# Causal attention in a decoder kernel: first-pass scores of four heads by key tile, second-pass mask applied by GpSimd, values two steps behind

## The chip, the core and the metric

The kernel runs on one core of a Trainium2 chip as one program. Its time is the device time of one execution in microseconds. The engines are TensorE (PE; PEld is its weight loads), VectorE (DVE), ScalarE (ACT), GpSimd (POOL) and SyncE (SP). Each has its own instruction stream and runs it in order; semaphores order the streams. Matmuls write PSUM, which has eight banks of 512 fp32 columns on 128 partitions.

## What is computed

A decoder of two layers on 1024 tokens of 128 features with a context of 6404 rows. In order: a small windowed attention, a cross attention, a mixing layer, a causal self-attention, a second cross attention and a mixture of eight experts, each behind a layer norm. The change touches only the causal self-attention:

```python
def _L1_attn_ref(X, q_proj, k_proj, v_proj, o_proj):   # 1024 tokens, 16 heads of 8
    q = jnp.einsum('hkd,bsd->bhsk', q_w, X)
    ...
    scores = jnp.einsum('bhqk,bhsk->bhqs', q, k) * scale
    scores = jnp.where(causal, scores, -jnp.inf)
    attn = jax.nn.softmax(scores, axis=-1)
    attn_out = jnp.einsum('bhqs,bhsk->bhqk', attn, v)
    return jnp.einsum('hdv,bhsv->bsd', o_w, attn_out)
```

## The kernel before, in words

The heads are four groups of four. A *lot* is one group `g` and one half `h` of the queries (512 queries); there are eight, in the order (0,0) (1,0) (0,1) (1,1) (2,1) (3,1) (2,0) (3,0), called lots 0 to 7 here. Every lot goes through two passes.

The *first pass* finds each query's largest score. Scores lie with queries on partitions. One *item* (`ITEMS`, line 1058) is one query tile `t` of 128, one head `i` and one half `c` of the keys: PE puts the mask on the diagonal tile with a matmul of an identity with `MASKN` (L1128), adds the scores (L1130, 128 to 512 columns), and DVE reduces them to one maximum a query in `MXC` (L1225). That makes 16 items for a lot with h = 0 and 32 for one with h = 1. For h = 1 DVE joins two maxima (L1211). POOL then splits the lot's maxima into a high and a low fp16 part in `MXP` by four small operations (L1242 to L1252). A *turn* item turns them with four matmuls (L1121), and DVE adds them to the queries `QS` (L1222), so that the second pass's scores come out with the maximum taken off. The turn of a lot stands `TURN_AFTER` = 6 items into the next lot's items, so that rows go on meanwhile.

The *second pass* works in 48 steps `STEPS2`, one lot and one key tile `k` each (4 steps for h = 0, 8 for h = 1). Scores lie with keys on partitions. In a step PE makes the scores of heads 0 and 1 (`scores(n, 0)`, banks 0 and 1), then of heads 2 and 3 (banks 2 and 3). A step is `width` columns for each head: 512, and 512, 384, 256, 128 on the four diagonal steps that end every lot. On those the mask comes from two matmuls of 128 columns a pair (L1144) ahead of the scores (L1147). ACT takes the exponential of a pair into `PB` (L1197), which holds three steps. `values(n)` (L1160) multiplies the probabilities with the values into bank 6, four heads side by side in strips of 32 columns. ACT keeps bank 6 at the end of a lot (L1188).

The order on PE is written out (lines 1165 to 1181). First `AHEAD` items run with seven PSUM banks, then PE waits until DVE has used them all. Then each step runs: `scores(n, 0)`, half of the step's first-pass items, `scores(n, 1)`, the other half, `values(n - 1)`. From then on, first-pass items share three banks (4, 5, 7); an item waits until DVE has reduced the one three places before it. `plan()` shares the items out to steps: it gives each step enough so that a lot's turn comes two steps before its first step. Before the change 33 items run ahead and the steps get 167: 79 items are done by the end of step 7 (steps 0 to 7 are lots 0 and 1), all by the end of step 40.

PE is in order, so a first-pass item that waits for a bank holds the next scores, and with them ACT.

Of the kernel before, what the change touches and what calls it, by code (L numbers as in the profile page):

```python
# [32 lines left out]
MAX_UNIT = 1024.0  # L33

# [10 lines left out]
def decoder_kernel(nc, a, out):  # L45


    with ExitStack() as ctx:
# [886 lines left out]
        AT3 = work(22528, GROUPS - 1, TOKENS)  # L935
        AT = [AT3[:, g, :] for g in range(GROUPS - 1)] + [OT[:, :]]
        LOTS = 2 * GROUPS
        MXC = sb("MXC", [P, LOTS, HT, HPG, 2])
# [12 lines left out]
        def head_row_weights(pool):  # L951
# [8 lines left out]
            pool.memset(MXP[:, :, :], 0.0).then_inc(s_cmz, 1)  # L960

# [104 lines left out]
        N2 = len(STEPS2)  # L1066
        START2 = [STEPS2.index((lot, 0)) for lot in range(LOTS)]
# [7 lines left out]
        def row_width(t, c):  # L1075
            return min(HALF, (t + 1) * P - c * HALF)

        def item_work(item):
            return 0 if item[0] == "turn" else row_width(item[2], item[3]) + 64
# [27 lines left out]

        BANK = [((4, 5, 7, 0, 1, 2, 3)[j % 7] if j < AHEAD else (4, 5, 7)[j % 3]) for j in range(len(ITEMS))]
        USER_BEFORE = [max([m for m in range(j) if BANK[m] == BANK[j]], default=None) for j in range(len(ITEMS))]

        with nc.Block() as block:
            @block.tensor
            def _(pe):
                def pass1(j):
# [9 lines left out]
                    _, lot, t, c, i = item  # L1124
                    g, width, diagonal = LOT[lot][0], row_width(t, c), c == t // HT
                    if diagonal:

                        pe.matmul(PS[:, b, width - P:width], IDB[:, :], MASKN[:, :], start=True, stop=False,  # L1128
                                  skip_group_check=True)
                    pe.matmul(PS[:, b, 0:width], QS[:, g, t * P:(t + 1) * P],  # L1130
                              KZ[:, g * HPG + i, c * HALF:c * HALF + width], start=not diagonal, stop=True,
                              skip_group_check=True).then_inc(s_c1, 1)

                def scores(n, pair):
# [3 lines left out]
                    diagonal = k * P >= h * HALF  # L1138
# [29 lines left out]
                for n in range(N2):  # L1168
# [10 lines left out]
                    if n >= 1:  # L1179
                        values(n - 1)  # L1180
# [497 lines left out]
```

## Time and profile before

| | us |
|---|---|
| median of 3 runs | 784.51 |
| lowest and highest | 783.99, 786.72 |
| the profiled execution | 786.07 |
| its span from first to last instruction | 784.2 |

| engine | busy us | share of the span |
|---|---|---|
| PE | 664.7 | 85% |
| PEld | 507.1 | 65% |
| DVE | 608.8 | 78% |
| ACT | 431.9 | 55% |
| POOL | 133.1 | 17% |

The two-pass part of the causal attention runs from 311.1 to 455.7 us of the span. A matmul's recorded duration holds its way through the array, and successive ones overlap, so the time that a matmul takes from PE is read from the distance between starts, not from the mean duration. Idle time in a row of groups is that of the engine just ahead of them, with what ended it.

### The profile page before, as it was taken

The page shows a single profiled execution, that of the slowest core. Times are in us where ns is not written, and L with a number is a line of the kernel's source. Part 1 is how long each engine was busy: PE and PEld are TensorE (multiplying, and loading weights), DVE is VectorE, ACT ScalarE, POOL GpSimd, SP SyncE. Part 2 cuts the span into 40 slices and gives each one's busy share as a digit, 9 for nine tenths or more (in the row PEclk, how much of TensorE's full clock was granted, in tenths as well). Part 3 has the DMA queues.
Part 4 walks back from the last instruction along what each step waited for, and adds up shares of the span by engine and source line. Part 5 has one row for each costly group of instructions (what it writes and reads, how often), then busy time and mean ns, then how long its engine had stood idle before and what let it go on. Part 6 is the DMA issues. An engine that isn't in the chain of part 4 may idle for free. (4 is left out here: it accounts for less than half of the span.)

```text
span 784.2 us, 14188 instructions
## 1 busy us (share of the span) xinstructions
PE 664.7 (85%) x5452; PEld 507.1 (65%) x5452; DVE 608.8 (78%) x1274; ACT 431.9 (55%) x714; POOL 133.1 (17%) x130
## 2 busy tenths in 40 slices
PE   2686989999999266699999869899999996598983
PEld 1474879999989143333344346799999895465663
DVE  4865798888884859888776245988888857899997
ACT  1635777777764023146666625776767663266551
POOL 2671400000001610100001010000000006346541
PEclk9869999999999658899999988999999997799997
DMA  8100000000000000000000000000000002011000
GB/s 253 54 1 2 1 1 2 1 2 1 1 1 2 0 0 1 0 1 1 2 2 1 1 1 2 1 2 1 2 1 1 1 2 84 28 28 55 27 0 27
DMA packets 9365, 11.60 MB, mean 15 GB/s; under 512 B 972, under 2 KB 7256, under 8 KB 9304
## 3 DMA queue, kind: packets, MB, share of 16 engines
q1 hardware_dynamic: 9160, 10.78, 4.5%
q8 instruction: 39, 0.64, 0.3%
q14 instruction: 22, 0.18, 0.1%
q10 hardware_dynamic: 144, 0.01, 0.0%
HBM read 10.26 MB, written 0.52 MB: 14 GB/s over the span
## 5 line engine op out<-in xcount | busy, mean ns | idle before, releaser
L744 PE MATMUL PS<-VN,BIG 128*128 128x129 f32 x1600 | 203.4, 276 | 3.4 <-ACT BIG L780 3.4
L744 PEld LDWEIGHTS PS<-VN,BIG 128*128 128x128 f32 x1600 | 190.0, 191 | 7.9 <-ACT BIG L780 6.1
L786 ACT ACTIVATE BIG<-PS 128x512 f32<-128x512 f32 x208 | 122.1, 588 | 62.2 <-PE PS L733 58.7
L807 DVE TENSOR_TENSOR RM<-PS,RM 128x512 f32<-128x512 f32 x192 | 128.3, 679 | 30.2 <-ACT BIG L786 29.5
L780 ACT ACTIVATE BIG<-BIG 128x512 f32<-128x512 f32 x208 | 126.4, 618 | 20.8 <-DVE BIG L847 20.2
L847 DVE TENSOR_TENSOR BIG<-BIG,PS 128x512 f32<-128x512 f32 x200 | 131.3, 679 | 0.0
L1225 DVE TENSOR_REDUCE MXC<-PS 128x1 f32<-128x512 f32 (+3 forms) x192 | 95.3, 551 | 26.8 <-PE PS L1130 25.8
L731 PE MATMUL PS<-QH,CT 128*128 128x256 f16 (+1 forms) x408 | 112.9, 277 | 1.6 <-PEq L639 1.0
L732 PE MATMUL PS<-QL,CT 128*128 128x256 f16 (+1 forms) x408 | 112.8, 276 | 0.0
L1197 ACT ACTIVATE BIG<-PS 128x1024 f32<-128x1024 f32 (+3 forms) x96 | 74.5, 811 | 69.3 <-PE PS L1147 68.9
L733 PE MATMUL PS<-QH,CT 128*128 128x256 f16 (+1 forms) x408 | 112.7, 276 | 0.0
L1424 PE MATMUL PS<-BIG 128*128 128x128 f16 (+1 forms) x320 | 69.8, 256 | 11.4 <-DVE BIG L1595 8.5
L1425 PE MATMUL PS<-BIG 128*128 128x128 f16 (+1 forms) x320 | 69.8, 255 | 0.0
L1426 PE MATMUL PS<-BIG 128*128 128x128 f16 (+1 forms) x320 | 69.3, 255 | 0.0
L1499 ACT ACTIVATE BIG<-PS,BIG 128x512 f32<-128x512 f32 x64 | 42.6, 703 | 45.9 <-PE PS L1426 45.9
L192 POOL TENSOR_TENSOR RS<-VE,NEGHALF 128x4 f32<-128x4 f32 x20 | 20.5, 1024 | 261.2 <-DVE VE L155 261.2
L1130 PE MATMUL PS<-BIG 128*128 128x512 f16 (+3 forms) x192 | 55.4, 341 | 1.4 <-DVE BIG L1222 1.0
L220 PE MATMUL PS<-SQUARES,XN 128*128 128x128 f32 x48 | 14.5, 434 | 41.4 <-DVE XN L160 41.2
L1147 PE MATMUL PS<-BIG 128*128 128x512 f16 (+3 forms) x192 | 47.5, 332 | 0.0
L1424 PEld LDWEIGHTS PS<-BIG 128*128 128x128 f16 x320 | 32.0, 100 | 23.5 <-issue 7.9
L731 PEld LDWEIGHTS PS<-QH,CT 128*128 128x128 f16 (+1 forms) x408 | 40.4, 99 | 8.1 <-issue 2.0
L732 PEld LDWEIGHTS PS<-QL,CT 128*128 128x128 f16 (+1 forms) x408 | 40.3, 99 | 5.7
(223 smaller groups left out, 960.0 us busy)
## 6 DMA issues: line engine op xcount, KB each, us to landing
BIG<-in_L_ffn_W SPq DMA_DIRECT2D x16, 256.0 KB, 3.0
VN<-in_ctx SPq DMA_DIRECT2D x1, 3200.0 KB
SQUARES<-in_squares SPq DMA_DIRECT2D x1, 960.0 KB, 4.8
ROWS_ALL<-in_rows SPq DMA_DIRECT2D x1, 576.0 KB, 6.0
X<-in_x SPq DMA_DIRECT2D x1, 512.0 KB, 4.1
SQUARES<-in_squares SPq DMA_DIRECT2D x1, 512.0 KB, 4.9
out<-X SPq DMA_DIRECT2D x2, 256.0 KB, 2.4
BF_ALL<-in_bf_squares SPq DMA_DIRECT2D x1, 96.0 KB, 4.7
```

The costliest lines, as they stand in the source:

```text
L731: pe.matmul(o, CTH[:, keys], QH[:, qs], start=True, stop=False)
L732: pe.matmul(o, CTH[:, keys], QL[:, qs], start=False, stop=False)
L733: mm = pe.matmul(o, CTL[:, keys], QH[:, qs], start=False, stop=True)
L744: mm = pe.matmul(PS[:, OUT_BANK[c % 2], t * QW:t * QW + P + 1], slot(b)[:, k * QW + t * P:k * QW + (t + 1) * P], v, start=(j == 0 and k == ...
L780: act.activation(slot(b), slot(b), ACT.Exp).then_inc(s_pr, 1)
L786: act.activation(slot(b), score_bank(b), ACT.Copy).then_inc(s_scc, 1)
L807: dve.tensor_tensor(r, score_bank(b), r, ALU.max).then_inc(s_ring, 1)
L847: dve.tensor_tensor(s2, s2, m.unsqueeze(1).broadcast_to([P, 2, QW]), ALU.subtract).then_inc(s_sub, 1)
L1197: act.activation(PB[:, n % 3, 2 * pair:2 * pair + 2, 0:width], PS[:, 2 * pair:2 * pair + 2, 0:width], ACT.Exp, scale=float(HD) ** -0.5).th ...
L1225: dve.tensor_reduce(MXC[:, lot, t % HT, i:i + 1, c], PS[:, BANK[j], 0:row_width(t, c)], AX.X, ALU.max).then_inc(s_c1m, 1)
L1424: pe.matmul(o, high, rhs_high, start=start, stop=False)
L1425: pe.matmul(o, high, rhs_low, start=False, stop=False)
```

## The change

The first pass takes four heads at once: an item is now one query tile `t` and one key tile `k` with k <= t, 512 columns (4 heads of 128 keys) each, with the mask of 512 columns on the diagonal item. A lot has 10 items for h = 0 and 26 for h = 1. DVE reduces an item to four maxima, one for each head, into `MXC`, which has four homes in turn and is preset to a very low number by POOL (at an earlier stage of the kernel). The join becomes one reduce over key tiles for every lot. A turn stands 4 items into the next lot. The planner counts each item as one; 17 items run ahead, 56 are done by the end of step 7.

The second pass has no mask matmuls. On the 32 diagonal steps POOL sets the masked corner of the probabilities to zero by `affine_select` on 128 x (4 x 128) fp32 of `PB`, in an order worked out with its work on the maxima (`pool_order`). `values` runs two steps behind, waits for POOL on masked steps, and `PB` holds four steps. ACT keeps a lot after the next lot's second step instead of its first.

```diff
-        PB = work(16384, 3 * HPG, HALF).rearrange("p (s i) q -> p s i q", i=HPG)
+        PBS = 4
+        PB = work(16384, PBS * HPG, HALF).rearrange("p (s i) q -> p s i q", i=HPG)
...
-        MXC = sb("MXC", [P, LOTS, HT, HPG, 2])
+        MXC = sb("MXC", [P, 4, HT, HPG, TT])
...
             pool.memset(MXP[:, :, :], 0.0).then_inc(s_cmz, 1)
+            pool.memset(MXC[:, :, :, :, :], NO_SCORE).then_inc(s_cmz, 1)
...
-        TURN_AFTER = 6
-        WHILE_TURNED = 10
+        TURN_AFTER = 4
+        WHILE_TURNED = 2
...
-            rows_of_lot = [("rows", lot, t, c, i) for t in range(h * HT, (h + 1) * HT) for c in range(h + 1)
-                           for i in range(HPG)]
+            rows_of_lot = [("rows", lot, t, k) for t in range(h * HT, (h + 1) * HT) for k in range(t + 1)]
...
+        MASKED_STEPS = [n for n, (lot, k) in enumerate(STEPS2) if k >= LOT[lot][1] * HT]
...
+        def pool_order():
+
+            at = [-1 if LAST_ROW[lot] < AHEAD else next(n for n in range(N2) if LAST_ROW[lot] in WITH_STEP[n])
+                  for lot in range(LOTS)]
+            order = [(n + 0.5, "mask", n) for n in MASKED_STEPS] + [(n, "maxima", lot) for lot, n in enumerate(at)]
+            return [(what, which) for _, what, which in sorted(order)]
...
-                        pe.matmul(PS[:, b, width - P:width], IDB[:, :], MASKN[:, :], start=True, stop=False,
-                                  skip_group_check=True)
-                    pe.matmul(PS[:, b, 0:width], QS[:, g, t * P:(t + 1) * P],
-                              KZ[:, g * HPG + i, c * HALF:c * HALF + width], start=not diagonal, stop=True,
+                        pe.matmul(PS[:, b, :], IDB[:, :], MASKN[:, :].unsqueeze(1).broadcast_to([P, HPG, P]), start=True,
+                                  stop=False, skip_group_check=True)
+                    pe.matmul(PS[:, b, :], QS[:, g, t * P:(t + 1) * P],
+                              KZ[:, g * HPG:(g + 1) * HPG, k * P:(k + 1) * P], start=not diagonal, stop=True,
                               skip_group_check=True).then_inc(s_c1, 1)
...
-                    if diagonal:
-                        for a in range(2):
-                            pe.matmul(PS[:, b + a, 0:P], IDB[:, :], MASKT[:, :], start=True, stop=False,
-                                      skip_group_check=True)
...
-                    pe.wait_ge(s_c2e, 2 * (n + 1))
+                    if n in MASKED_STEPS:
+                        pe.wait_ge(s_c2k, MASKED_STEPS.index(n) + 1)
+                    else:
+                        pe.wait_ge(s_c2e, 2 * (n + 1))
...
-                    if n >= 1:
-                        values(n - 1)
+                    if n >= 2:
+                        values(n - 2)
+                values(N2 - 2)
                 values(N2 - 1)
...
-                    if k == 0 and lot >= 1:
+                    if k == 1 and lot >= 1:
                         keep(lot - 1)
...
-                    dve.tensor_tensor(MXL[:, :, :], MXC[:, lot, :, :, 0], MXC[:, lot, :, :, 1],
+                    dve.tensor_reduce(MXL[:, :, :], MXC[:, maxima_home(lot), :, :, 0:(LOT[lot][1] + 1) * HT], AX.X,
                                       ALU.max).then_inc(s_c1j, 1)
...
-                    dve.tensor_reduce(MXC[:, lot, t % HT, i:i + 1, c], PS[:, BANK[j], 0:row_width(t, c)], AX.X,
-                                      ALU.max).then_inc(s_c1m, 1)
+                    dve.tensor_reduce(MXC[:, maxima_home(lot), t % HT, :, k], PS[:, BANK[j], :].rearrange("p (i q) -> p i q", q=P),
+                                      AX.X, ALU.max).then_inc(s_c1m, 1)
...
+                def mask(n):
+                    pool.wait_ge(s_c2e, 2 * (n + 1))
+                    own = PB[:, n % PBS, :, 0:P]
+                    pool.affine_select(out=own, in_=own, pattern=[[0, HPG], [1, P]], compare_op=ALU.is_ge, fill=0.0,
+                                       base=0, channel_multiplier=-1).then_inc(s_c2k, 1)
+
+                for what, which in POOL_ORDER:
+                    if what == "mask":
+                        mask(which)
+                    else:
+                        maxima_into_parts(which)
```

## Rows read from the trace of the kernel before

**Rows 1.** The page's busy time of each engine, share of the span, instructions.

```profile
PE 664.7 (85%) x5452; PEld 507.1 (65%) x5452; DVE 608.8 (78%) x1274; ACT 431.9 (55%) x714; POOL 133.1 (17%) x130
```

**Rows 2.** Windows: stretch and length, busy us (instructions) by engine, granted clock, DMA.

```profile
311.10:325.80 14.70, 8.88 (x68) 5.80 (x68) 13.72 (x33) 0.00 (x0) 0.99 (x4) 0.85 0.01 2
325.80:355.30 29.50, 26.95 (x196) 11.79 (x197) 23.72 (x47) 11.78 (x17) 1.98 (x8) 0.90 0.00 1
355.30:438.70 83.40, 82.14 (x657) 34.08 (x654) 60.43 (x121) 54.47 (x69) 3.97 (x16) 1.00 0.01 1
438.70:455.70 17.00, 13.27 (x140) 5.51 (x138) 2.08 (x3) 11.85 (x19) 0.99 (x4) 1.00 0.01 2
```

**Rows 3.** Windows: the second pass of lots 2, 3, 4 and 5.

```profile
355.30:377.80 22.50, 21.94 (x171) 8.95 (x168) 18.18 (x36) 13.87 (x17) 0.99 (x4) 1.00 0.01 1
377.80:399.70 21.90, 21.49 (x168) 8.56 (x166) 17.51 (x34) 13.73 (x17) 0.99 (x4) 1.00 0.01 1
399.70:419.70 20.00, 19.85 (x164) 8.33 (x162) 13.89 (x29) 13.51 (x17) 0.99 (x4) 1.00 0.00 1
419.70:438.70 19.00, 18.87 (x162) 8.24 (x160) 10.85 (x22) 13.37 (x18) 1.00 (x4) 1.00 0.00 1
```

**Rows 4.** Timeline of PE in lot 5: start, us, operation, instructions merged.

```profile
423.82 0.60 PE L1147 MATMUL PS<-BIG 128*128 128x512 f16 x2
424.26 0.22 PE L1128 MATMUL PS<-BF_ALL 128*128 128x128 bf16 x1
...
424.54 0.22 PE L1128 MATMUL PS<-BF_ALL 128*128 128x128 bf16 x1
424.59 0.22 PE L1130 MATMUL PS<-BIG 128*128 128x128 f16 x1
...
425.70 1.07 PE L1160 MATMUL PS<-BIG 128*32 128x512 f32 x8
426.70 0.60 PE L1147 MATMUL PS<-BIG 128*128 128x512 f16 x2
```

**Rows 5.** Groups by line and form: busy us, mean ns, idle before and releaser.

```profile
L1144 PE MATMUL PS<-BF_ALL 128*128 128x128 bf16 x128 | 18.0, 224 | 3.9 <-DVE MXC L1225 3.3 <-ACT BIG L1197 0.5
L1222 DVE TENSOR_TENSOR BIG<-PS,BIG 128x512 f16<-128x512 f32 x8 | 5.5, 688 | 5.5 <-PE PS L1121 5.5
L1197 ACT ACTIVATE BIG<-PS 128x1024 f32<-128x1024 f32 x48 | 47.2, 1025 | 46.4 <-PE PS L1147 46.4
```

**Rows 6.** Timeline of DVE before step 0: merged reduces, idle before them.

```profile
311.52 8.14 DVE L1225 TENSOR_REDUCE MXC<-PS 128x1 f32<-128x128 f32 x22 [0.73 <-PE PS L1130]
320.15 0.69 DVE L1222 TENSOR_TENSOR BIG<-PS,BIG 128x512 f16<-128x512 f32 x1 [0.49 <-PE PS L1121]
320.75 4.99 DVE L1225 TENSOR_REDUCE MXC<-PS 128x1 f32<-128x256 f32 x10
```

**Rows 7.** Timeline of DVE elsewhere: two reduces that give several outputs.

```profile
663.55 0.21 DVE L1538 TENSOR_REDUCE BIG<-BIG 128x8 f32<-128x64 f32 x1
674.18 0.69 DVE L1556 TENSOR_REDUCE BIG<-BIG 128x64 f32<-128x512 f32 x1
```

**Rows 8.** Groups of POOL by form: the nearest to a select on 512 elements.

```profile
L279 POOL TENSOR_TENSOR BIG<-VN,BIG 128x512 f16<-128x512 f32 x12 | 14.6, 1249 | 8.6 <-ACT BIG L272 8.6
L959 POOL COPY SQUARES<-SQUARES 128x128 f32<-128x128 f32 x6 | 2.2, 417 | 0.1
L960 POOL MEMSET MXP<- 128x512 f16 x1 | 0.5, 532 | 0.0
```

**Rows 9.** Timeline of lots 6 and 7: the last turn, and the end.

```profile
440.54 0.25 POOL L1242 TENSOR_SCALAR MXN<-MXC 128x16 f32<-128x16 f32 x1 [13.74 <-DVE MXC L1225]
...
441.95 0.38 PE L1121 MATMUL PS<-IDH,MXP 128*128 128x128 f16 x4 [2.23 <-POOL MXP L1252]
...
443.27 1.51 ACT L1197 ACTIVATE BIG<-PS 128x768 f32<-128x768 f32 x2
...
453.57 0.66 ACT L1197 ACTIVATE BIG<-PS 128x256 f32<-128x256 f32 x2 [0.38 <-PE PS L1147]
...
454.77 0.60 ACT L1188 ACTIVATE OT<-PS 128x512 f32<-128x512 f32 x1 [0.55 <-PE PS L1160]
```

**Rows 10.** Windows: where the clock is low at the first steps.

```profile
324.60:331.50 6.90, 5.49 (x24) 2.52 (x24) 4.14 (x9) 1.57 (x2) 0.99 (x4) 0.51 0.00 0
```

More of the change, by code:

```diff
@@ L33 @@
 MAX_UNIT = 1024.0
+NO_SCORE = -3.0e38
 SQ = ["ident", "L0_attn_Wq", "L0_attn_Wk", "L0_attn_Wv", "blocks", "wfb_f", "wfb_r", "L0_attn_Wo", "L0_xattn_Wq",
@@ L931, in decoder_kernel @@
         VA = work(12288, TT, HEADS, STRIP)
[L932 removed]
+        PBS = 4
+        PB = work(16384, PBS * HPG, HALF).rearrange("p (s i) q -> p s i q", i=HPG)
         HEAD_ROWS = SQUARES[:, 1:9, :].rearrange("p (w g) d -> p w (g d)", w=2)
[L935 to L936 removed]
+        AT = [work(2048, TOKENS), work(3072, TOKENS), work(24576, TOKENS), OT[:, :]]
         LOTS = 2 * GROUPS
[L938 removed]
+        MXC = sb("MXC", [P, 4, HT, HPG, TT])
         MXN = sb("MXN", [P, HT, HPG])
@@ L1073, in columns, with maxima_home @@
             return first, HALF - first
-        def row_width(t, c):
-            return min(HALF, (t + 1) * P - c * HALF)
+        def maxima_home(lot):
+            half = LOT[lot][1]
+            return 2 * half + sum(LOT[m][1] == half for m in range(lot)) % 2
         def item_work(item):
-            return 0 if item[0] == "turn" else row_width(item[2], item[3]) + 64
+            return 0 if item[0] == "turn" else 1
         def plan():
@@ L1148, in scores @@
                                        QS[:, g, h * HALF + first:(h + 1) * HALF],
-                                       start=not diagonal, stop=True, skip_group_check=True)
+                                       start=True, stop=True)
                     mm.then_inc(s_c2, 1)
@@ L1215, in _ @@
                     for lot in range(LOTS):
-                        if LOT[lot][1] == 1 and j == LAST_ROW[lot] + 1:
+                        if j == min(LAST_ROW[lot] + 1, len(ITEMS) - 1):
                             join(lot)
@@ L1223, in _, with maxima_into_parts @@
                         continue
-                    _, lot, t, c, i = item
-                    dve.tensor_reduce(MXC[:, lot, t % HT, i:i + 1, c], PS[:, BANK[j], 0:row_width(t, c)], AX.X,
-                                      ALU.max).then_inc(s_c1m, 1)
+                    _, lot, t, k = item
+                    half = LOT[lot][1]
+                    if k == 0 and t == half * HT:
+                        dve.wait_ge(s_cmz, 2)
+                        before = [m for m in range(lot) if LOT[m][1] == half]
+                        if len(before) >= 2:
+                            dve.wait_ge(s_c1j, before[-2] + 1)
+                    dve.tensor_reduce(MXC[:, maxima_home(lot), t % HT, :, k], PS[:, BANK[j], :].rearrange("p (i q) -> p i q", q=P),
+                                      AX.X, ALU.max).then_inc(s_c1m, 1)
             @block.gpsimd
             def _(pool):
-                for lot, (g, h) in enumerate(LOT):
+                def maxima_into_parts(lot):
                     parts = MXP[:, :, :].rearrange("p t (i r) -> p t i r", r=STRIP)
                     high, low = (parts[:, :, :, MAX_ROWS.start + k] for k in range(2))
-                    pool.wait_ge(s_c1m, LAST_ROW[lot])
-                    if h == 1:
-                        pool.wait_ge(s_c1j, sum(x[1] for x in LOT[:lot + 1]))
-                        maxima = MXL[:, :, :]
-                    else:
-                        maxima = MXC[:, lot, :, :, 0]
+                    pool.wait_ge(s_c1j, lot + 1)
                     if lot >= 1:
                         pool.wait_ge(s_c1n, 2 * lot)
-                    pool.tensor_scalar(MXN[:, :, :], maxima, -1.0 / MAX_UNIT, None, ALU.mult).then_inc(s_c1k, 1)
+                    pool.tensor_scalar(MXN[:, :, :], MXL[:, :, :], -1.0 / MAX_UNIT, None, ALU.mult).then_inc(s_c1k, 1)
                     if lot >= 1:
                         pool.wait_ge(s_c1m, ITEMS.index(("turn", lot - 1)) + 1)
-                    else:
-                        pool.wait_ge(s_cmz, 1)
                     pool.wait_ge(s_c1k, 2 * lot + 1)
```

15 lines of the change are left out of this document (8 added, 7 removed).

## The prediction

> **What bounds the kernel now.** I went from the whole to the stage. The page's engine line [rows 1] has PE busiest and nothing near full, a mean over many stages, so it only says that the change has to be judged where it acts. The windows cut its stage, 311.1 to 455.7 us, into four stretches [rows 2], and each has another limit.
>
> Ahead of step 0 and in steps 0 to 7 (44.2 us together) DVE works 13.72 + 23.72 = 37.4 us. It is what the others wait for: PE feeds it item by item as banks come free. 6.8 us of the 44.2 are DVE's idle time, at the first item, at the turns (0.49 us at the first one [rows 6]) and where PE is away at values and scores.
>
> Lots 2 to 5 (83.4 us) are PE's. Busy time can't show that (a busy PE counts overlapping matmuls twice), so I count PE by the distance of starts [rows 4]: two matmuls of 512 columns take 0.44 us, so 0.43 ns a column; a mask of 128 takes 0.05 us; a step's values of 512 columns take 1.00 us, and by the same reading 0.77, 0.57 and 0.36 us for 384, 256 and 128. A lot with h = 1 has 13,312 score columns (5.55 us), 16 second-pass masks (0.85), values (5 x 1.00 + 1.70 = 6.70) and a turn (0.21). To that come the first-pass columns that the planner lays into its steps: 6.73, 6.40, 5.22 and 4.18 us. The sums are 20.0, 19.7, 18.5 and 17.5 us, beside 22.5, 21.9, 20.0 and 19.0 measured [rows 3]. So PE is at work for 75.7 of 83.4 us, and 2.5, 2.2, 1.5 and 1.5 us a lot are left over: most where DVE is busiest (18.18 us in lot 2), least where it has slack. Where DVE is busy, these are waits for a bank.
>
> The last stretch, lots 6 and 7 (17.0 us), has hardly any DVE work. It is a chain of scores, exponentials and values, with one halt: PE waits 2.23 us for POOL's parts of the last maxima before the last turn [rows 9].
>
> **The change part by part.** *First pass on PE.* 192 items with 73,728 score and 16,384 mask columns become 144 items with 144 x 512 = 73,728 and 32 x 512 = 16,384. The sum is the same, so PE gains nothing here. Only the share of the steps moves: in lots 2 to 5 it becomes 6.40, 6.40, 6.61 and 3.62 us, 0.5 us more than before.
>
> *First pass on DVE.* Two groups of merged reduces give its price [rows 6]: 22 with 6,144 columns take 8.14 us, ten with 4,096 take 4.99; so 0.094 us for each reduce and 0.99 ns a column, 0.60 us for 512. 48 reduces fewer save 48 x 0.094 = 4.5 us, of some 100 in the stage. Four outputs instead of one should cost nothing: 512 elements to 64 outputs take 0.69 us [rows 7], as long as the recorded 512 to one. The joins become eight reduces of 64 or 128 elements, near 0.21 us [rows 7], 0.25 with the wait for its own engine.
>
> *Ahead and steps 0 to 7.* 53 rows, 3 turns and 3 joins are now done here: 53 x 0.60 + 3 x 0.69 [rows 5] + 3 x 0.25 = 34.6 us of DVE. What idle time comes on top? As before, 6.8 us, is the upper end; and 0.5 us for the first item, since PE now streams 1,024 columns before DVE can start. The lower end is 4.0: each bank now holds 0.60 us of work where it often held 0.2 or 0.3, so three full banks (1.8 us) cover values and scores (1.4 us), and the 4 rows that run while a lot's maxima are split last 2.4 us instead of some 1.8. PE's clock is part of this: it was at 1.2 GHz (0.51 of full) from 324.6 to 331.5 [rows 10], after PE had stood through the wait ahead of step 0; that wait is now shorter, since DVE has two items behind the turn instead of ten, but I don't count on the clock staying up. So 38.6 to 41.9 us; I take 41.2, nearer to the idle time seen: **-3.0 us**, ends -5.6 and -2.3.
>
> *Second-pass masks.* 128 matmuls go, 0.05 us each. In lots 2 to 5 that is 4 x 0.85 = 3.4 us on the bound engine. With the first-pass shares above the sums become 18.9, 18.9, 19.1 and 16.1 = 72.9 us. The remainder: at 1.5 us a lot (lots 4 and 5 today) 78.9; by how busy DVE will be (16.5 us in lots 2 to 4, near lot 3's 17.5 of 21.9) 2.3, 2.3, 2.0 and 1.5 = 8.1, so 81.0. A row holds its bank from start to the end of its reduce, some 1.2 us, and the fourth row of a step is the one that waits, about 0.1 us; so I take 1.8 a lot, 80.1 us: **-3.3 us**, ends -4.5 and -2.4.
>
> *Select on POOL.* The trace has none. Its nearest rows [rows 8] are a memset of 512 (0.53 us, no input), a two-input operation on 512 (1.25) and a strided copy of 128 (0.417, so 1.67 for 512). I take 1.1, nearest to the two-input row since the select reads one input but makes an index. 32 of them are 35 us on an engine that is idle in this stage but for 7.9 us [rows 2]. Values two steps behind give each about 1.6 us even in the short steps; so where a lot follows, they are hidden and cost nothing. Behind a waiting POOL operation stand the next lot's maxima, for which the next turn waits; in lots 2 to 5 that is 4 x 1.1 + 1.3 of some 19 us.
>
> The Trainium skill speaks against this part. Its page "GPSIMD Engine Reference" (section 3.1, elementwise cycle accounting) gives a simple loop on 512 elements 769 ns, but some 12 cycles an element where the code branches on data. If the select is of that kind, it would be 512 x 12 / 1.2 GHz = 5.1 us by estimate; with that the stage would be POOL's and the time near 831 us. The rows of POOL's ordinary operations on 512 elements bear out the first figure, not the second; no row here shows a select.
>
> *ACT.* The same exponentials, 1.03 us for a pair [rows 5]. Keeping a lot after the second step instead of the first lets the next lot's first values wait for it.
>
> *Lots 6 and 7.* Gains: the last lot's one remaining row now stands earlier in step 40, so the halt at the turn shortens by some 0.6 us, join included; four steps paced by PE lose 0.21 us of masks each, 0.85. Losses: at the two places where a lot is kept, values wait for ACT, 0.4 us each; and the end. Today the last exponentials start at 453.57 and the stage ends 1.8 us later [rows 9]. After the change come the exponentials (0.66), two selects that queue up (those of the last two steps, 2.2), the last values (0.5) and the copy (0.60), less about 0.6 of overlap: 3.4, so 1.6 more. Sum -0.6 - 0.85 + 0.8 + 1.6 = **+1.0 us**; with a select of 0.53 us -0.3, with one of 1.67 +2.8.
>
> *Presetting MXC* (512 elements, 0.53 us as the memset [rows 8]) lies beside the first cross attention, where POOL has nothing due; uncovered it would cost that.
>
> Sum: -3.0 - 3.3 + 1.0 = -5.3 us. From the profiled execution, 786.07 us (span 784.2 and 1.8 around it), that gives 780.8. It lies 1.56 us above the median 784.51, so against the median I predict **779.2 us**.
>
> **The rivals.** *Nothing to speak of.* The columns of the first pass are the same, and DVE's saving is small. If every lot keeps lot 2's remainder of 2.5 us (full banks make PE wait as often), lots 2 to 5 take 82.9 us, -0.5; with -1.1 in the front, DVE's saving there eaten by idle time, and +1.0 at the end the time is 784.51 - 0.6 = 783.9. For it: three banks, as before. Against: lots 4 and 5 show 1.5 with variable items.
>
> *POOL becomes the bound, slower.* Lots 6 and 7 have eight selects and some 13 us for them; steps 0 to 7 have eight and three lots' maxima (3.9 us) in 29 us; lots 2 to 5 four and 1.3 us in 19.5 each. So the tail breaks first: all gains (6.3 us without the tail) are gone when 8c - 13 = 6.3, at c = 2.4 us a select. At c = 3 us it is 8 x 3 - 13 = 11 us late, and the time 784.51 - 6.3 + 11 = 789.2; beyond c = 3.2 the front breaks as well, and beyond 4.5 the middle. At c = 5 the three are 27, 15 and 7 us late and the time is 784.51 - 6.3 + 49 = 827; that has a chance of 0.06 of its own, the rest of the case 0.10. (The page named above is what speaks for it.) Against: no ordinary POOL row on 512 elements is over 1.67 us. For: none of them makes an index or selects.
>
> **How the numbers follow.** A measurement here can tell about 0.5% from no change, 3.9 us: faster is under 780.6, slower over 788.4. The forecast case has a chance of 0.62; its ends add up to 774.2 (-5.6, -4.5, -0.3) and 782.6 (-2.3, -2.4, +2.8), and about three quarters of it lie under 780.6. The even case has 0.22, nearly all of it "same". POOL as the bound has 0.16, nearly all of it "slower", with a long tail that the range leaves out. So faster 0.50, same 0.33, slower 0.17; range 775 to 787, which reaches over the even case and leaves out the POOL case and a little of the best.
>
> **What would show it.** In the profile of the changed kernel: reduces of 512 to 4 at the same 0.68 us recorded; step 0's first scores some 2 to 3 us sooner than 325.80, while each of lots 2 to 5 lasts 20 to 21 us except lot 5 near 18; a select near 1.1 us, and PE waiting on it only at the end. I am wrong if the select takes over 2 us or PE waits for it inside lots 2 to 5, if lots 2 to 5 stay over 82 us (the remainder grew), or if steps 0 to 7 aren't paced by DVE.

## The result, and the profile after

| | before | after |
|---|---|---|
| median of 4 runs, us | 784.56 | 775.02 |
| lowest and highest | 783.99, 786.72 | 773.49, 776.14 |
| the profiled execution (its span) | 786.07 (784.2) | 773.49 (771.8) |

The medians differ by 9.5 us. The ratio on record is 0.986, with a 95% interval of 0.9844 to 0.9876, a little more than the two medians give (0.988); either way the kernel is faster, by 1.2 to 1.6%. The forecast was 779.2 us, a gain of 5.3.

The two profiled executions differ by 12.6 us, more than the medians. Only 9.3 of that lies in the stage that was changed: it lasts 144.57 us before and 135.27 after, from its first matmul to the next stage's. The rest lies in stages with the same work, but for POOL's preset of MXC and the places of a few buffers. The stage itself starts at 311.1 us in the one profile and at 309.3 in the other, and between 309.1 and 312.7 over all profiles of this study. So below I compare stretches of the stage, and use whole times only for differences over some 2 us.

The windows of the four stretches after the change, to be read against [rows 2] (columns as there). From step 8 on, they begin with PE's first scores, those of [rows 2] and [rows 3] with the first exponentials, which come some 0.5 us later:

```profile
309.30:321.20 11.90, 7.36 (x28) 2.76 (x29) 10.65 (x18) 0.00 (x0) 0.99 (x4) 0.79 0.01 2
321.20:349.10 27.90, 24.59 (x132) 7.82 (x133) 24.37 (x41) 11.58 (x17) 6.58 (x16) 0.90 0.00 1
349.10:426.90 77.80, 77.80 (x509) 25.50 (x510) 60.05 (x98) 53.34 (x68) 13.70 (x33) 1.00 0.00 1
426.90:444.60 17.70, 13.06 (x119) 4.13 (x118) 1.60 (x3) 11.65 (x19) 6.20 (x13) 1.00 0.00 0
```

And lots 2 to 5, against [rows 3]:

```profile
349.10:369.30 20.20, 20.20 (x131) 6.70 (x132) 17.04 (x28) 13.34 (x17) 3.42 (x9) 1.00 0.00 1
369.30:389.40 20.10, 20.10 (x131) 6.62 (x130) 17.03 (x28) 13.33 (x17) 3.32 (x9) 1.00 0.00 1
389.40:409.80 20.40, 20.40 (x133) 6.75 (x133) 16.48 (x27) 13.33 (x17) 3.62 (x9) 1.00 0.00 1
409.80:426.90 17.10, 17.10 (x118) 5.43 (x119) 9.50 (x15) 13.33 (x17) 3.34 (x9) 1.00 0.00 1
```

Each lot is 1.7 to 2.4 us shorter except lot 4 (0.4 longer, since it now has more of the first pass beside it). PE's busy time equals the stretch; before, 1.3 us were missing. That is too coarse to see what went. (It never exceeds the stretch. The prediction says that it counts overlapping matmuls twice; it does not, but the modelled ends hide waits.) In the table below, stretches run between first exponentials of steps, and every one is split the same way for all kernels:

| us | ahead, steps 0 to 7 | lots 2 to 5 | lots 6 and 7 | stage |
|---|---|---|---|---|
| before | 44.23 | 83.33 | 17.01 | 144.57 |
| after | 40.37 | 77.77 | 17.13 | 135.27 |
| first_pass_alone | 41.28 | 81.66 | 18.22 | 141.17 |
| second_pass_alone | 42.79 | 79.73 | 18.20 | 140.72 |
| two_behind_alone | 44.03 | 82.89 | 17.97 | 144.90 |
| matmul_masks | 41.60 | 81.44 | 18.49 | 141.53 |
| one_behind | 40.07 | 80.84 | 17.34 | 138.25 |
| select_four_times | 40.39 | 87.10 | 31.11 | 158.60 |
| two_more_reduces | 40.38 | 78.42 | 17.71 | 136.50 |
| four_more_reduces | 40.37 | 79.22 | 17.67 | 137.27 |
| no_first_masks | 39.44 | 74.99 | 16.92 | 131.35 |
| no_first_masks_later_turn | 39.44 | 74.99 | 15.33 | 129.76 |

So the change gains 3.86 us in front (forecast 3.0), 5.56 in lots 2 to 5 (forecast 3.3, ends 2.4 and 4.5), and loses 0.12 at the end (forecast 1.0). The largest miss is in lots 2 to 5. Two groups give the new prices, of the reduce (L1244) and the select (L1269):

```profile
L1244 DVE TENSOR_REDUCE MXC<-PS 128x4 f32<-128x512 f32 x144 | 90.4, 684 | 21.1 <-PE PS L1144 20.9
L1269 POOL TENSOR_SCALAR_AFFINE_SELECT BIG<-BIG 128x512 f32<-128x512 f32 x32 | 20.2, 635 | 34.1 <-ACT BIG L1210 34.1
```

**PE's time in lots 2 to 5, booked (the ledger, as it is called below).** A matmul of 512 columns starts 0.216 us before the next one where nothing holds it, one of 384 0.163, of 256 0.109, of 128 0.056. For every matmul of the stretch I took the distance to the next start and booked what lies over that under what follows: a wait if a first-pass item follows, "way to values" if the first values of a step follow. The distances between the matmuls of a step's values are booked whole as values.

| us in lots 2 to 5 | before | after | first_pass_alone | second_pass_alone | one_behind | four_more_reduces | no_first_masks |
|---|---|---|---|---|---|---|---|
| scores of the second pass | 22.53 | 22.53 | 22.53 | 22.53 | 22.53 | 22.53 | 22.53 |
| their masks | 3.70 | 0 | 3.70 | 0 | 0 | 0 | 0 |
| values | 26.83 | 26.83 | 26.82 | 26.83 | 26.83 | 26.83 | 26.83 |
| first-pass items with their masks | 23.06 | 23.32 | 23.32 | 23.06 | 23.32 | 23.32 | 19.44 |
| turns | 0.90 | 0.90 | 0.90 | 0.90 | 0.90 | 0.90 | 0.90 |
| way to values | 3.01 | 3.04 | 3.04 | 3.03 | 5.92 | 3.05 | 3.14 |
| waits ahead of first-pass items | 3.06 | 0.81 | 0.80 | 3.10 | 0.81 | 2.23 | 1.61 |
| other | 0.30 | 0.34 | 0.54 | 0.34 | 0.54 | 0.35 | 0.55 |

From before to after, the masks give 3.70 and the waits 2.25, and the larger share of the first pass takes 0.26 back; 5.69 in sum, beside 5.56 measured. The way to values is 0.094 us a step on the mean of the 32 steps, before and after. In the timeline of PE before, a wait is seen where the distance is longer than the columns: 359.00 to 359.54 is 0.54 us for 384 columns (0.163), though only 0.21 of it is listed as idle, since the modelled end of a matmul hides the rest.

```profile
358.94 0.23 PE L1128 MATMUL PS<-BF_ALL 128*128 128x128 bf16 x1
359.00 0.33 PE L1130 MATMUL PS<-BIG 128*128 128x384 f16 x1
359.54 0.23 PE L1128 MATMUL PS<-BF_ALL 128*128 128x128 bf16 x1 [0.21 <-DVE MXC L1225]
359.60 0.33 PE L1130 MATMUL PS<-BIG 128*128 128x384 f16 x1
```

The same place of a step after the change. From 353.04 to 353.67, two rows take 0.63 us instead of 0.43: 0.09 of wait for the second, and 0.09 on the way to values.

```profile
352.18 0.59 PE L1144 MATMUL PS<-BIG 128*128 128x512 f16 x2
352.61 0.59 PE L1156 MATMUL PS<-BIG 128*128 128x512 f16 x2
353.04 0.69 PE L1144 MATMUL PS<-BIG 128*128 128x512 f16 x2
353.67 0.42 PE L1172 MATMUL PS<-BIG 128*32 128x128 f32 x8
```

### The profile page after: what moved, and what is told of

It reads as the page before. It is cut to its first block and busy times, and to the rows that moved or that the text cites. A ratio compares the mean times of both kernels' runs of the same rounds, so it can differ in the third digit from the quotient of the medians.

```text
span 771.8 us, 13642 instructions
## 1 busy us (share of the span) xinstructions
PE 653.2 (85%) x5180; PEld 489.1 (63%) x5180; DVE 604.8 (78%) x1230; ACT 429.6 (56%) x714; POOL 153.1 (20%) x163
## 5 line engine op out<-in xcount | busy, mean ns | idle before, releaser
L732 PE MATMUL PS<-QH,CT 128*128 128x256 f16 (+1 forms) x408 | 111.3, 273 | 1.6 <-PEq L640 1.0
L734 PE MATMUL PS<-QH,CT 128*128 128x256 f16 (+1 forms) x408 | 111.2, 273 | 0.0
L733 PE MATMUL PS<-QL,CT 128*128 128x256 f16 (+1 forms) x408 | 111.2, 273 | 0.0
L1244 DVE TENSOR_REDUCE MXC<-PS 128x4 f32<-128x512 f32 x144 | 90.4, 684 | 21.1 <-PE PS L1144 20.9
L1448 PE MATMUL PS<-BIG 128*128 128x128 f16 (+1 forms) x320 | 70.5, 258 | 10.8 <-DVE BIG L1619 8.5
L1449 PE MATMUL PS<-BIG 128*128 128x128 f16 (+1 forms) x320 | 70.6, 257 | 0.0
L1450 PE MATMUL PS<-BIG 128*128 128x128 f16 (+1 forms) x320 | 70.0, 257 | 0.0
L1144 PE MATMUL PS<-BIG 128*128 128x512 f16 x144 | 50.5, 403 | 1.9 <-DVE MXC L1244 1.8
L1156 PE MATMUL PS<-BIG 128*128 128x512 f16 (+3 forms) x192 | 46.5, 334 | 2.6 <-DVE MXC L1244 1.3
```

Source lines behind the costliest of these rows:

```text
L732: pe.matmul(o, CTH[:, keys], QH[:, qs], start=True, stop=False)
L733: pe.matmul(o, CTH[:, keys], QL[:, qs], start=False, stop=False)
L734: mm = pe.matmul(o, CTL[:, keys], QH[:, qs], start=False, stop=True)
L1244: dve.tensor_reduce(MXC[:, maxima_home(lot), t % HT, :, k], PS[:, BANK[j], :].rearrange("p (i q) -> p i q", q=P), AX.X, ALU.max).then_inc( ...
L1448: pe.matmul(o, high, rhs_high, start=start, stop=False)
L1449: pe.matmul(o, high, rhs_low, start=False, stop=False)
```

## The experiments

The expectations name theories in capitals. EQUAL ITEMS, also EQUAL SIZES: it is that all items have the same size which lets PE wait less for banks. MASK MATMULS: taking the second-pass masks off PE is worth more than their 0.05 us each. TWO BEHIND: running the values later gains by itself. DVE LOAD: PE waits less because DVE has less to do. Whole times are medians, with the ratio to the kernel before and its 95% interval. The kernel before ran again beside each series and took 786.05 us beside the first four kernels and 786.06 beside the next four; the expected whole times start from the medians of the first table, where it took 784.56, and are that much low. So the theories are judged by the stretches.

### The two halves of the change, each alone

first_pass_alone is the changed kernel with the second pass put back; second_pass_alone is the kernel before with the new second pass.

```diff
 first_pass_alone, from the changed kernel
-                    if n in MASKED_STEPS:
-                        pe.wait_ge(s_c2k, MASKED_STEPS.index(n) + 1)
-                    else:
-                        pe.wait_ge(s_c2e, 2 * (n + 1))
+                    pe.wait_ge(s_c2e, 2 * (n + 1))
...
+                        for a in range(2):
+                            pe.matmul(PS[:, b + a, 0:P], IDB[:, :], MASKT[:, :], start=True, stop=False,
+                                      skip_group_check=True)
...
-                    if n >= 2:
-                        values(n - 2)
-                values(N2 - 2)
+                    if n >= 1:
+                        values(n - 1)
...
-                    if k == 1 and lot >= 1:
+                    if k == 0 and lot >= 1:
```

> The changed first pass alone (items of four heads by key tile, joins, turn 4 items in); the second pass as before, with its mask matmuls and values one step behind. Lots 2 to 5 (first exponentials of step 8 to those of step 40) took 83.3 us before and 77.8 us with the whole change; PE's counted work there would be 72.9 + 3.4 = 76.3 us. Theory EQUAL ITEMS (items of one size end PE's waits for banks): the remainder falls to the 4.9 us of the changed kernel, so 81.2 us; the time about 778.5 us. Theory MASK MATMULS (the second-pass masks cost PE far more than 0.05 us each, as they stand ahead of scores that wait for ACT): the remainder stays, 83 to 84 us, the time about 781. Theory TWO BEHIND (values two steps behind take waits out of PE): as MASK MATMULS. All: steps ahead and 0 to 7 shorter by 3 to 4 us.

Measured: 782.29 us, 0.995 (0.9928 to 0.9972). Lots 2 to 5 take 81.66 us. The waits are those of the whole change (0.80 us), with the old masks and the old order of values. The front gains 2.95 us (3 to 4 expected), and the end takes 1.21 us more, which no theory had. Its windows have nearly the same DVE work as after, and each lot is longer by some 0.9 us, the price of 16 masks:

```profile
349.90:370.90 21.00, 21.00 (x147) 7.55 (x146) 17.18 (x29) 13.58 (x17) 0.99 (x4) 1.00 0.00 1
370.90:392.00 21.10, 21.10 (x147) 7.59 (x148) 17.27 (x29) 13.58 (x17) 1.00 (x4) 1.00 0.00 1
```

second_pass_alone:

```diff
-        PB = work(16384, 3 * HPG, HALF).rearrange("p (s i) q -> p s i q", i=HPG)
+        PBS = 4
+        PB = work(16384, PBS * HPG, HALF).rearrange("p (s i) q -> p s i q", i=HPG)
...
-                        for a in range(2):
-                            pe.matmul(PS[:, b + a, 0:P], IDB[:, :], MASKT[:, :], start=True, stop=False,
-                                      skip_group_check=True)
...
-                    pe.wait_ge(s_c2e, 2 * (n + 1))
+                    if n in MASKED_STEPS:
+                        pe.wait_ge(s_c2k, MASKED_STEPS.index(n) + 1)
+                    else:
+                        pe.wait_ge(s_c2e, 2 * (n + 1))
...
-                    if n >= 1:
-                        values(n - 1)
+                    if n >= 2:
+                        values(n - 2)
...
+                    pool.affine_select(out=own, in_=own, pattern=[[0, HPG], [1, P]], compare_op=ALU.is_ge, fill=0.0,
+                                       base=0, channel_multiplier=-1).then_inc(s_c2k, 1)
...
```

> The changed second pass alone (select on POOL, no mask matmuls, values two behind, four steps of probabilities); the first pass as before. EQUAL ITEMS: lots 2 to 5 lose the 64 mask matmuls and nothing else, 83.3 - 3.4 = 79.9 us; ahead and steps 0 to 7 are DVE's and change by less than 1 us; the time about 781 us. MASK MATMULS: 78 us in lots 2 to 5, the time about 779. TWO BEHIND: the same 78 us.

Measured: 782.86 us, 0.9954 (0.9934 to 0.9975). Lots 2 to 5 take 79.73 us, 3.60 less than before, which is the 3.70 of the masks; the waits stay at 3.10. The front gains 1.44 us where less than 1 was expected, and the end loses 1.19. What follows: in lots 2 to 5 the two halves act on two different terms and add up (1.67 + 3.60 = 5.27 of 5.56). MASK MATMULS has fallen.

### The rest of the second pass without the select

two_behind_alone is the kernel before with four steps of probabilities and the values two steps behind; matmul_masks is the changed kernel with the masks back on PE and no select.

```diff
 two_behind_alone, from the kernel before
...
-                    if n >= 1:
-                        values(n - 1)
+                    if n >= 2:
+                        values(n - 2)
+                values(N2 - 2)
...
```

> Only values two steps behind, with four steps of probabilities and a lot kept after the next lot's second step; both passes' masks and the first pass as before. EQUAL ITEMS and MASK MATMULS: lots 2 to 5 stay within 0.5 us of 83.3; the time within 1 us of the kernel before, or up to 1 us over it at the end of the stage. TWO BEHIND: lots 2 to 5 shorter by 2 us, the time about 782.5.

```diff
 matmul_masks, from the changed kernel
-            order = [(n + 0.5, "mask", n) for n in MASKED_STEPS] + [(n, "maxima", lot) for lot, n in enumerate(at)]
+            order = [(n, "maxima", lot) for lot, n in enumerate(at)]
...
+                        for a in range(2):
+                            pe.matmul(PS[:, b + a, 0:P], IDB[:, :], MASKT[:, :], start=True, stop=False,
+                                      skip_group_check=True)
...
```

> The changed kernel with the second-pass mask matmuls put back in place of the select; values stay two behind. EQUAL ITEMS: lots 2 to 5 are 77.8 + 3.4 = 81.2 us (64 matmuls at 0.053 us), the time about 779 us. MASK MATMULS: 83 us or more, the time about 781.

Measured: two_behind_alone 786.17 us, 0.9994 (0.998 to 1.0008); lots 2 to 5 82.89 us, 0.44 less, all of it in waits ahead of first-pass items, and 0.96 more at the end. matmul_masks 781.95 us, 0.9936 (0.9917 to 0.9954); lots 2 to 5 81.44 us, so the select is worth 3.67 us there, again the price of the masks. With the changed items it leaves the waits as they are (0.8 us here and in first_pass_alone), and no run shows the 2 us of the theory: TWO BEHIND has fallen.

### The values one step behind, the select kept

```diff
-                    if n >= 2:
-                        values(n - 2)
-                values(N2 - 2)
+                    if n >= 1:
+                        values(n - 1)
...
-                    if k == 1 and lot >= 1:
+                    if k == 0 and lot >= 1:
```

> The changed kernel with values one step behind again, so that on masked steps they wait for POOL. A select takes 0.63 us; after the exponentials that it needs, PE has 0.33 to 0.43 us of scores and 0.2 to 0.4 us of first-pass work before the values. EQUAL ITEMS: a wait of 0.1 to 0.3 us on each masked step, lots 2 to 5 at 79 to 81 us instead of 77.8, steps 41 to 47 longer by 1 to 2 us, the time 777 to 779. TWO BEHIND: lots 2 to 5 over 82.

Measured: 777.42 us, 0.9895 (0.9868 to 0.9922). Lots 2 to 5 take 3.07 us more than after, and 2.88 of that is on the way to values, where PE waits for the select: 0.18 us on each of 16 masked steps. This is what the second step of delay hides. The end takes only 0.21 us more, where 1 to 2 were expected.

### A select that takes four times as long

```diff
-                        pe.wait_ge(s_c2k, MASKED_STEPS.index(n) + 1)
+                        pe.wait_ge(s_c2k, 4 * MASKED_STEPS.index(n) + 4)
...
-                    pool.affine_select(out=own, in_=own, pattern=[[0, HPG], [1, P]], compare_op=ALU.is_ge, fill=0.0,
-                                       base=0, channel_multiplier=-1).then_inc(s_c2k, 1)
+                    for again in range(4):
+                        pool.wait_ge(s_c2k, 4 * MASKED_STEPS.index(n) + again)
+                        pool.affine_select(out=own, in_=own, pattern=[[0, HPG], [1, P]], compare_op=ALU.is_ge, fill=0.0,
+                                           base=0, channel_multiplier=-1).then_inc(s_c2k, 1)
```

> The changed kernel with every select done four times over on the same data (the result is the same), one after the other, some 2.9 us a masked step with the waits between. It tests the rival of a slow select and its order of breaking. If the working of the prediction is right: lots 6 and 7 have 8 x 2.9 = 23 us of selects for some 13 us, so they end about 10 us later; steps 0 to 7 have 23 + 4 us in 27 us, up to 2 us later; lots 2 to 5 have 4 x 2.9 + 1.3 = 13 of 20 us a lot and don't change. The time 785 to 788. If POOL's work is on PE's path everywhere (values wait for each select): 32 x 2.2 = 70 us more, 845.

Measured: 803.64 us, 1.0229 (1.0203 to 1.0255). The expected 785 to 788 us are missed by far: the front is unchanged, lots 2 to 5 take 9.3 us more, which was not expected, and the end takes 14.0 more instead of 10. The timeline has 24 selects in one block of the end that take 17.10 us, so 2.85 us for a masked step, and shows the first of lot 2's:

```profile
366.12 0.25 POOL L1256 TENSOR_SCALAR MXN<-MXL 128x16 f32<-128x16 f32 x1 [10.01 <-DVE MXL L1224]
...
367.28 10.66 POOL L1271 TENSOR_SCALAR_AFFINE_SELECT BIG<-BIG 128x512 f32<-128x512 f32 x15
...
370.08 1.06 PE L1172 MATMUL PS<-BIG 128*32 128x512 f32 x8 [0.67 <-POOL BIG L1271]
...
372.96 0.85 PE L1172 MATMUL PS<-BIG 128*32 128x384 f32 x8 [1.26 <-POOL BIG L1271]
...
451.45 17.10 POOL L1271 TENSOR_SCALAR_AFFINE_SELECT BIG<-BIG 128x512 f32<-128x512 f32 x24
```

The waits of the stretch of lots 2 to 5 (engine, line, waited for; sum, times, longest):

```profile
PE PS L1172 <- POOL BIG L1271: 8.4, 11, 1.3
```

POOL has idle time in every lot (10.01 us ahead of the maxima at 366.12) and is still the bound: a lot's four selects come together, on its last four steps, which are the short ones, and each is due two steps later. The first of them started at 367.28, as soon as POOL had split the maxima, and PE stood for it until 370.08 and for the next until 372.96. The order on POOL has a part in this: step 12's exponentials were done at 365.07, but the maxima stand ahead of that select, and they waited for DVE until 366.12. So the first select started 2.2 us later than its data allowed. How much of the 9.3 us is the order's and how much the burst's was not tried.

### DVE loaded again

Two or four more reduces a lot on DVE, from data at rest to a place that nobody reads. The items stay as after the change.

```diff
+                    if j >= 56 and j % 13 == 0:
+                        dve.tensor_reduce(UNREAD[:, (j - 56) // 13:(j - 56) // 13 + 1],
+                                          VA[:, 0, :, :].rearrange("p h s -> p (h s)"), AX.X, ALU.max)
```

(four_more_reduces has 7 in place of 13.)

> The changed kernel with two more DVE reduces (512 SBUF elements into an unread place, holding no bank) among the 26 or 27 items of each of lots 2 to 4, one in lot 5, so that DVE is as busy there as it was before in lot 2 (17.0 + 1.2 = 18.2 us). In lots 2 to 5 the remainder over PE's counted work fell from 2.5, 2.2, 1.5, 1.5 us to 1.3, 1.3, 1.3, 1.0. Theory EQUAL SIZES (the even size of items ends the waits for banks): lots 2 to 4 stay at 20.2, 20.2, 20.4 within 0.3 us each. Theory DVE LOAD (what fell is DVE's work a lot): the remainder returns to lot 2's 2.5, lots 2 to 4 at 21.2 to 21.6 us.

> The same with four more reduces a lot in lots 2 to 4 and two in lot 5: DVE's work in lots 2 to 4 is 17.0 + 2.5 = 19.5 us, over PE's counted 18.9. EQUAL SIZES: DVE is now the bound, a lot lasts DVE's work and little more, 20.2 to 20.9 us. DVE LOAD: 22 us or more in lots 2 to 4, since waits for banks add to DVE's work.

Measured, in one run each: 779.23 and 780.77 us, beside 785.85 for the kernel before. Windows of lots 2 to 4 with two more, then of lots 2 and 3 with four more:

```profile
351.40:371.60 20.20, 20.20 (x131) 6.67 (x130) 17.98 (x30) 13.34 (x17) 3.38 (x9) 1.00 0.00 1
371.60:391.80 20.20, 20.20 (x131) 6.67 (x130) 17.98 (x30) 13.34 (x17) 3.38 (x9) 1.00 0.01 2
391.80:412.70 20.90, 20.50 (x132) 6.70 (x131) 17.57 (x29) 13.33 (x17) 3.55 (x9) 1.00 0.00 1
```

```profile
352.20:373.20 21.00, 20.44 (x131) 6.58 (x132) 19.07 (x32) 13.46 (x17) 3.37 (x9) 1.00 0.00 1
373.20:393.70 20.50, 20.34 (x131) 6.60 (x132) 18.98 (x32) 13.46 (x17) 3.42 (x9) 1.00 0.01 2
```

With 17.98 us of DVE work lots 2 and 3 are as long as after (20.20 and 20.19 us, beside 20.16), and PE waits 0.31 us in each. Before, lot 2 had 18.18 us of such work and 1.36 of waits, lot 3 17.51 and 1.03 [rows 3]. With 19.07 us lot 2's waits are 1.09, still under the 1.36. One point doesn't fit: lot 4 with two more has only 17.57 us of work and waits 0.84 us.

The trace shows why. In lot 4 an extra reduce stands right ahead of the reduce of a step's first row. The fourth row takes the bank of that first row, which now comes free one reduce later, and waits 0.57 us where it waited for nothing after the change:

```profile
395.24 2.48 DVE L1245 TENSOR_REDUCE MXC<-PS 128x4 f32<-128x512 f32 x4 [0.23 <-PE PS L1145]
397.64 0.67 DVE L1248 TENSOR_REDUCE UNREAD<-BIG 128x1 f32<-128x512 f32 x1
398.23 2.47 DVE L1245 TENSOR_REDUCE MXC<-PS 128x4 f32<-128x512 f32 x4
...
398.97 0.39 PE L1145 MATMUL PS<-BIG 128*128 128x512 f16 x1 [0.40 <-DVE MXC L1245]
```

In lots 2 and 3 the extra reduces stand behind a step's first row or in steps of two or three rows, and cost next to nothing. (In four_more_reduces an extra reduce ahead of a step's first row costs 0.57 us in lot 2 and nothing in lot 3.) So DVE LOAD, by which DVE's work in a lot sets the waits, has fallen: at 17.5 to 18.2 us of work the waits are 0.31 to 0.84 us with the changed items, and 1.03 and 1.36 with the old ones. What DVE has to do just ahead of the reduce that frees the bank matters too.

EQUAL SIZES is not shown by itself. No run separates the equal size from what came with it: fewer items (90 in lots 2 to 5, 114 before), at most four in a step (up to seven before), and each filling its bank. The trace of the kernel before speaks for it in so far: a step of lot 3 that has four items of 512 columns has 0.09 us of wait, as after the change, while the step ahead of it, with one item of 512 and four of 384, has waits of 0.32 and 0.24. From 384.47 to 385.09, two rows take 0.62 us, as in the lines of the changed kernel above:

```profile
384.47 0.69 PE L1130 MATMUL PS<-BIG 128*128 128x512 f16 x2
385.09 1.06 PE L1160 MATMUL PS<-BIG 128*32 128x512 f32 x8
```

### The first pass without its masks

The maximum is then taken over the whole diagonal tile, also over keys that are masked later. It is taken off all scores of a query alike, so that the softmax is the same but for rounding.

```diff
-                    if diagonal:
-
-                        pe.matmul(PS[:, b, :], IDB[:, :], MASKN[:, :].unsqueeze(1).broadcast_to([P, HPG, P]), start=True,
-                                  stop=False, skip_group_check=True)
...
-                              KZ[:, g * HPG:(g + 1) * HPG, k * P:(k + 1) * P], start=not diagonal, stop=True,
+                              KZ[:, g * HPG:(g + 1) * HPG, k * P:(k + 1) * P], start=True, stop=True,
```

> The changed kernel without the first pass's 32 mask matmuls of 512 columns: the largest score of a query is then taken over the whole diagonal tile, and it cancels in the softmax, so the function computed is the same but for rounding. If lots 2 to 5 are PE's throughout, they lose 16 x 0.215 = 3.4 us (74.4 us); ahead and steps 0 to 7 are DVE's and lose under 0.7 us (the first item); lots 6 and 7 0.2. The time about 771 us. If bank waits fill the gap, since a step's four items then come sooner than DVE reduces them: 76 us or more in lots 2 to 5, the time 773.

Measured: 771.33 us, 0.9819 (0.979 to 0.9848), the fastest kernel of the study by its median. Lots 2 to 5 gain 2.78 us where 3.4 was expected. The ledger has 3.88 us less for first-pass items, but these now follow each other faster and waits rise from 0.81 to 1.61. The front gains 0.93 us, where under 0.7 was expected.

no_first_masks_later_turn also moves the last turn from step 40 to step 41, so that PE has scores and values to do while POOL splits the last maxima.

```diff
-                if len(ITEMS) - upto == 1:
-                    upto += 1
+                if len(ITEMS) - done == 1:
+                    upto = done + 1
...
-            at = [-1 if LAST_ROW[lot] < AHEAD else next(n for n in range(N2) if LAST_ROW[lot] in WITH_STEP[n])
+            at = [-1 if LAST_ROW[lot] < AHEAD else next(n for n in range(N2) if LAST_ROW[lot] - (lot == LOTS - 1) in WITH_STEP[n])
```

> As the run without first-pass masks, and the last turn moved from step 40 to step 41, with its maxima still ahead of step 40's select on POOL. PE stood 2.06 us ahead of that turn in the changed kernel. If the halt is POOL's chain of four small operations and PE has other work meanwhile: shorter by 1.3 to 1.9 us than without first-pass masks alone, about 769.3 us. If the halt only moves (the turn still comes before POOL is done): less than 0.7 us.

Measured: the end gains 1.59 us (1.3 to 1.9 expected), and PE's halt ahead of the last turn is 0.61 us. POOL is not done sooner; PE has other work meanwhile:

```profile
430.18 0.38 PE L1135 MATMUL PS<-IDH,MXP 128*128 128x128 f16 x4 [0.61 <-POOL MXP L1260]
```

The whole time is 771.58 us, 0.9824 (0.9799 to 0.9848). Some 769.3 was expected, and the two medians can't be told apart: 1.6 us is less than the earlier stages vary by (the stage starts at 309.5 us in the one profile and at 312.7 in the other).

## Why the prediction was right and wrong

**What bounds each stretch: right for lots 2 to 5, in part for the front.** DVE's work in lots 2 to 5 is the same before and after (60.43 and 60.05 us), and the time still fell by 5.56 as PE's work and waits fell. The front was put down to DVE alone, but it also answers to PE's work: it gains 1.44 us in second_pass_alone and a further 0.93 without the first-pass masks.

**Prices: right where rows showed them.** A reduce of 512 to four outputs takes 684 ns, as forecast from [rows 7]. The masks came to 3.70 us in lots 2 to 5 where 3.4 was counted (0.058 us each, not 0.05), and the larger share of the first pass costs 0.26 instead of 0.5. These two errors make up 0.5 us of the fall of the remainder below, from 7.6 to 4.9. The fixed price of a reduce, 0.094 us, was read from merged rows and is too high: by the starts of successive reduces, 128 columns take 0.198 us and 512 take 0.598, so 0.064 us and 1.04 ns a column. The 48 reduces fewer thus save 3.1 us and not 4.5. The sum used only the 0.60 us for 512, which is right. Two more slips change nothing in the forecast: the sums of columns use 0.417 ns a column although 0.43 stands beside them (0.422 by the ledger), and a select of 1.67 us gives +2.1 at the end by the same sum, not +2.8.

**The remainder of lots 2 to 5: the step that failed.** I took what was left over after counting PE's columns, 7.6 us, and held 1.5 us a lot for the least that could be left, because lots 4 and 5 had it; for the changed kernel I took 1.8, so 7.2 in all. Measured against the same counted sums, 4.9 us are left (77.8 - 72.9). The ledger shows what the 7.6 were: 3.06 of waits, 3.01 on the way to values, and some 1.5 of pitches that I had rounded down and of small rest. Of these only the waits fell much, and they were 1.36, 1.03, 0.37 and 0.30 a lot: they became 0.27, 0.28, 0.27 and 0.00. I had named the right mechanism (the fourth row of a step waits, about 0.1 us) and added 0.3 a lot for it, close to the 0.27 measured; but I added it to a floor of 1.5 that held waits already and rounded pitches besides, and gave lot 5, where DVE has slack and nothing waits now, the same. My upper end went by how busy DVE would be in a lot, and the runs with more reduces show that this alone does not set the waits. So the term that failed is the remainder, taken as 7.2 us and measured as 4.9: 2.3 us of the 4.2 missing from the forecast. The front has 0.9 more, and the end 0.9.

**The front: inside its ends.** 3.86 us instead of 3.0 (ends 2.3 and 5.6). The stretch took 40.4 us where I had 41.2. Step 0's first scores start 11.86 us after the stage's start, 14.70 before. So 2.84 us of the gain lie ahead of step 0, and 1.02 in steps 0 to 7, where the new first pass alone gains 0.10 and the new second pass alone 1.44. I had put the second pass's masks at nothing in this stretch, as DVE was the bound; that was wrong, by some part of 1.4 us. TensorE's clock is at 1.2 GHz (0.50 of full) at the first steps again, from 321.2 to 325.0 us and for part of the next stretch, after PE had stood 3.20 us at the first turn and 1.33 ahead of step 0; before, it was there for 6.9 us [rows 10]. How much of the 0.9 us above the forecast this makes was not measured. The timeline of PE, then the windows:

```profile
318.78 0.38 PE L1135 MATMUL PS<-IDH,MXP 128*128 128x128 f16 x4 [3.20 <-POOL MXP L1264]
...
321.15 1.03 PE L1156 MATMUL PS<-BIG 128*128 128x512 f16 x2 [1.33 <-DVE MXC L1244]
```

```profile
321.20:325.00 3.80, 3.80 (x9) 1.11 (x10) 2.36 (x4) 1.02 (x1) 0.00 (x0) 0.50 0.00 0
325.00:328.50 3.50, 2.69 (x12) 0.88 (x11) 2.78 (x7) 1.83 (x2) 1.53 (x5) 0.76 0.00 0
```

**The select: cheaper than taken.** 0.635 us instead of 1.1, nearer to the memset of [rows 8] than to the two-input operation that I had chosen. The Trainium skill's page "GPSIMD Engine Reference" (section 3.1) gives 769 ns for a simple loop on 512 elements and some 12 cycles an element for branching that depends on data; the trace is near the first figure, even under it, and the estimate of 5.1 us from the second is eight times what was measured.

**The end: one size off, one gain not there.** Forecast +1.0, measured +0.12. From the last exponentials to the end it is 2.51 us instead of 1.80, so +0.7 where +1.6 was forecast; the cheaper select explains it:

```profile
441.75 0.66 ACT L1210 ACTIVATE BIG<-PS 128x256 f32<-128x256 f32 x2 [0.39 <-PE PS L1156]
...
442.48 0.64 POOL L1269 TENSOR_SCALAR_AFFINE_SELECT BIG<-BIG 128x512 f32<-128x512 f32 x1 [0.42 <-ACT BIG L1210]
...
443.66 0.60 ACT L1201 ACTIVATE OT<-PS 128x512 f32<-128x512 f32 x1 [1.25 <-PE PS L1172]
```

The halt at the last turn is 2.06 us, where 0.6 was to be gained from 2.23 [rows 9]; the last row still stood in step 40 with the turn right behind it, and no_first_masks_later_turn shows that a turn one step later, with PE's work of a step in between, is what shortens it.

```profile
430.31 0.38 PE L1135 MATMUL PS<-IDH,MXP 128*128 128x128 f16 x4 [2.06 <-POOL MXP L1264]
```

The end remains partly open: each half of the change alone lengthens it by 1.2 us and both together by 0.12. In the half-changed kernels the first exponentials after step 40 come up to 1.07 us later than after (5.37 us behind step 40's instead of 4.30 in second_pass_alone), or those of the step after them do (7.68 instead of 6.18 in first_pass_alone). That the places of turn, keep and values collide there is argued, not shown.

**The rivals.** "Nothing to speak of" kept lot 2's 2.5 us for every lot; measured are 2.3 us fewer waits in lots 2 to 5, since 1.36 of lot 2's 2.5 us were waits and fell to 0.27. "POOL becomes the bound" stood on a select over 2.4 us, and the select takes 0.635. But its price was wrong too: at 2.85 us a masked step its formula gives 784.51 - 6.3 + (8 x 2.85 - 13) = 788.0 us, and 803.64 was measured. It reckoned with POOL's sum over a lot (13 of some 20 us) and left out that a lot's four selects come in one burst with a due time each, behind the next lot's maxima; so the middle breaks together with the end, and the front not at all.

## What to carry to other kernels

Where an in-order engine is the bound, book its time by the distance of starts, and split what is left over by what follows each gap, into a fixed cost that stays and waits that can go, before taking any of it as a floor. A consumer that is nearly 90% busy need not make its producer wait (17.98 of 20.20 us here, with 0.31 us of waits): look at what stands just ahead of the work that frees the buffer, not at the load over a lot. For work that comes in bursts, as four selects at the end of each lot, price it against the time until each is due, not against the engine's load over the lot, and ask what stands ahead of it in the engine's order.

## What the runs showed of the hardware

In lots 2 to 5 PE goes from a first-pass row (fp16) to the first values (fp32) in 0.092 to 0.104 us beyond the row's columns, for rows of 128 to 512 columns (3.01 us in 32 steps before, 3.04 after); no row lists it as idle, and what it is made of was not tried. Successive reduces from PSUM on DVE start 0.198 us apart at 128 columns and 0.598 at 512 (there with one output or four). A select on 128 x 512 fp32 in place takes 0.635 us on POOL, and 0.71 each when four follow one another with a wait between them (17.10 us for 24).
